# A two-layer graph kernel: each edge gathers x and both edge sums of its dst node and works out x1 itself, and the dense node stage runs beside gathers and scatters

## The diff under test

- `agg_src`, `x` and `agg_dst` become the three 64-wide parts of the rows of one `table` (N + spare rows, 192 wide). Scatters of the sums stage go to row `3 * node + part`, for which one operation more works out the target. The table is cleared in rows of 64 floats at a stride of 192: the first part ahead of the first scatter, the third beside the 12 shared steps. In the sums stage `x + b2` is also written to the middle part, `same` of chain s is stored to memory (`same_kept`), and `acc` is cleared. `b2` in x is made up for in the bias (`b1x`).
- Dense and edge stage become one loop of 98 steps. In a step GpSimd gathers four tiles of 192-wide rows and scatters the messages of six steps before. The other engines put three quads of tiles through the dense layers: one of the gathered edge rows, two of a chunk of 8 x 128 nodes. For the edges x1 goes on to the message, with Wq and Wk folded into one matrix, so that z = x1 Wq Wk^T. For the nodes x1 is kept: the first 32 chunks in the core (`held`), the others in memory.
- VectorE does both layernorms with their last multiplication (GpSimd's before) and the sum of the two edge sums. `same` is read back and no longer computed twice.
- The last stage adds `x1` to `acc` on GpSimd and takes 50 chunks of at most 16 x 128 nodes.

The diff, cut to its core:

```diff
+    ROW = 3 * F
+    RP = 792
+    ZR = RP // (2 * SHARED)
+    table = nc.dram_tensor("table", (NT, ROW), F32).ap()
+    sums = table.rearrange("n (s f) -> (n s) f", f=F)
...
             def clear_sums(part, first, runs, zeroed):
+                place = table.rearrange("(p r) w -> p r w", p=P)[:, bass.ds(first, runs), part * F:(part + 1) * F]
+                sp.dma_start(place, zeros[:, 0:F].unsqueeze(1).to_broadcast([P, runs, F])).then_inc(zeroed, 16)
...
             sp.wait_ge(S["zero_made"], 1)
-            clear(agg_src, 0, ZR // 2, S["src_zeroed"])
+            clear_sums(0, 0, RP // 2, S["as_zeroed"])
...
+            clear_sums(0, RP // 2, RP // 2, S["as_zeroed"])
...
+            def sums_step(i, off):
+                load_attr(i, off + 2)
+                load_x(i, off + 1)
+                store_x(i, off - 1)
+                store_same(i, off - 1)
             def shared_step(i, off):
+                sums_step(i, off)
                 reuse(sp, chain[1]["scatter"], 16 * G * k)
-                clear(agg_dst, 2 * k, 1, S["dst_zeroed"])
+                clear_sums(2, 2 * ZR * k, ZR, S["ad_zeroed"])
                 sp.wait_ge(chain[0]["scatter"], 16 * G * k + 16 * G)
-                clear(agg_dst, 2 * k + 1, 1, S["dst_zeroed"])
+                clear_sums(2, 2 * ZR * k + ZR, ZR, S["ad_zeroed"])
...
+            def nodes_step(i, off, stores=True):      # SyncE: node rows, same, x1
+                    reuse(sp, S["res"], quad_of(k - 4, 3))
+                    sp.dma_start(nin[off % 4][0:rows(k), :], nodes_of(table, k)).then_inc(node_in[off % 4], 16)
...
+            def edges_step(i, off):                   # GpSimd
+                    pool.wait_ge(S["gidx"], k + 1)
+                    reuse(pool, S["res"], quad_of(k - 4, 1))
+                if exists(at(i, off - LAG)[0]):
+                    scatter(2, acc, 0, i, off - LAG)
+                if exists(k):
+                    gather(i, off)                    # now rows of 192
...
+            def both_step(i, off):                    # ScalarE
+                copy_turned(i, off, 0)
+                copy_turned_x1(i, off - 2)
+                relu(i, off - 1, 2)
+                copy_turned(i, off, 1)
+                square("e_", i, off - 1)
+                relu(i, off, 0)
+                root("e_", i, off - 1)
+                copy_turned(i, off, 2)
+                relu(i, off, 1)
+                square("n_", i, off - 1)
+                copy_message(i, off - 3)
+                root("n_", i, off - 1)
+                stage_gidx(i, off + 3)
...
+            def both_step(i, off):                    # TensorE
+                    pe.wait_ge(S["e_x1"], k + 1)      # k = step - 2
...
+                turn(i, off, 0)
+                turn_x1(i, off - 2)
+                project(i, off - 1, 0)
+                hidden(i, off - 1, 2)
+                turn(i, off, 1)
+                project(i, off - 1, 1)
+                hidden(i, off, 0)
+                project_edges(i, off - 2)
+                sum_messages(i, off - 3)
+                turn(i, off, 2)
+                project(i, off - 1, 2)
+                hidden(i, off, 1)
...
+            def both_step(i, off, kept=False):        # VectorE
+                add_residual(i, off - 1, 0)
+                deviate("e_", i, off - 1)
+                add_sums("e_", i, off + 1)
+                add_sums("n_", i, off + 1)
+                sum_squares("e_", i, off - 1)
+                add_residual(i, off - 1, 1)
+                add_residual(i, off - 1, 2)
+                deviate("n_", i, off - 1)
+                normalize("e_", i, off - 1)
+                message(i, off - 2)
+                sum_squares("n_", i, off - 1)
+                split_message(i, off - 2)
+                normalize("n_", i, off - 1, kept)
```

More of the change, by code:

```diff
@@ L114, in for_chains, with views @@
             return [slots_of(make, f"{name}{c}_", *args, slots=slots) for c in "sd"]
+        def views(tile, n, w):
+            return [tile[:, k * w:(k + 1) * w] for k in range(n)]
         zeros = sb("zeros", [P, ZW])
@@ new lines, in build @@
+        qk = sb("qk", [P, G * F])
+        alpha = sb("alpha", [P, G * HEADS])
+        alpha_w = sb("alpha_w", [P, G * HEADS])
+        msg = sb("msg", [P, G * F])
+        acc_in, x1_in = views(node_rows, 4, JL * F), views(edge_rows, 4, JL * F)
+        sq_last = [node_rows[:, (4 + s) * JL * F:(5 + s) * JL * F] for s in range(2)]
+        y_last = views(node_out, 4, JL * F)
+        total_l = slots_of(sb, "total_l", [P, JL])
+        sqsum_l = slots_of(sb, "sqsum_l", [P, JL])
+        std_l = slots_of(sb, "std_l", [P, JL])
@@ L220, in build @@
         chain = [{n: sem(f"{n}_{c}") for n in
-                  ("col", "row", "same", "moved", "target", "sum", "pay", "scatter", "landed")}
+                  ("col", "row", "same", "moved", "node", "target", "sum", "pay", "scatter", "landed")}
                  for c in ("s1", "d1", "s2")]
         block = ctx.enter_context(nc.Block())
[L226 to L241, removed]
+        def all_sums_landed(eng):
+            eng.wait_ge(chain[0]["scatter"], 16 * (TL + 1))
+            eng.wait_ge(chain[1]["scatter"], 16 * (TL + 1))
+            for s in range(2):
+                eng.wait_ge(x_stored[s], 16 * ((SB - s) // 2 + 1))
@@ new lines, in _ @@
+            clear_acc(PIECES - 1)
+            for k in range(SB // 4 * 4 - 4, SB + 2):
+                sums_step(0, k)
+            all_sums_landed(sp)
+            sp.wait_ge(chain[0]["sum"], SB + 1)
+            for s in range(4):
+                sp.wait_ge(same_stored[s], 16 * ((SB - s) // 4 + 1))
+            def nodes_step(i, off, stores=True):
+                k, s = at(i, off)
+                if exists(k):
+                    reuse(sp, S["res"], quad_of(k - 4, 3))
+                    sp.dma_start(nin[off % 4][0:rows(k), :], nodes_of(table, k)).then_inc(node_in[off % 4], 16)
+                    reuse(sp, chain[2]["sum"], k - 3)
+                    w = tiles(k) * (tiles(k) + 1) // 2 * P
+                    sp.dma_start(same[0][off % 4][:, 0:w], same_kept[bass.ds(k * P, P), 0:w]).then_inc(
+                        same_in[off % 4], 16)
+                k = at(i, off - 4)[0]
+                if exists(k) and stores and not (isinstance(k, int) and k < HELD):
+                    sp.wait_ge(S["n_x1"], k + 1)
+                    sp.dma_start(nodes_of(x1, k), x1n[off % 4][0:rows(k), :]).then_inc(x1_stored[off % 4], 16)
@@ new lines, in _, with load_last @@
+            with sp.Fori(HELD // 4 + 1, SB // 4) as i:
+                for n in range(4):
+                    nodes_step(i, n)
+            for k in range(SB // 4 * 4, SB + 5):
+                nodes_step(0, k)
+            sp.wait_ge(chain[2]["scatter"], 16 * (TL + 1))
+            sp.wait_ge(S["n_x1"], SB + 1)
+            for s in range(4):
+                sp.wait_ge(x1_stored[s], 16 * ((SB - s) // 4 + 1 - HELD // 4))
+            def load_last(i, off, kept=False):
+                f, s = at(i, off)
+                n, c = last_size(f)
+                reuse(sp, S["f_out"], f - 3)
+                sp.dma_start(acc_in[off % 4][0:n, 0:c * F], last_nodes(acc, f)).then_inc(f_in[off % 4], 16)
+                if not kept:
+                    reuse(sp, S["f_add"], f - 3)
+                    sp.dma_start(x1_in[off % 4][0:n, 0:c * F], last_nodes(x1, f)).then_inc(f_in[off % 4], 16)
@@ L332, in _ @@
             for n in range(8):
-                load_acc(0, n)
-            with sp.Fori(2, LCHUNKS // 4) as i:
+                load_last(0, n, kept=True)
+            with sp.Fori(2, HELD // 8) as i:
                 for n in range(4):
-                    load_acc(i, n)
-            for q in range(LCHUNKS // 4 * 4, LCHUNKS + 1):
-                load_acc(0, q)
+                    load_last(i, n, kept=True)
+            with sp.Fori(HELD // 8, CH // 4) as i:
+                for n in range(4):
+                    load_last(i, n)
@@ L340, in _ @@
+            for f in range(CH // 4 * 4, CH + 2):
+                load_last(0, f)
             for s in range(4):
-                sp.wait_ge(f_stored[s], 16 * ((LCHUNKS - s) // 4 + 1))
+                sp.wait_ge(f_stored[s], 16 * ((CH + 1 - s) // 4 + 1))
         @block.gpsimd
@@ new lines, in _, with add_last @@
+            for n in range(8):
+                edges_step(0, n)
+            with pool.Fori(2, SB // 4) as i:
+                for n in range(4):
+                    edges_step(i, n)
+            for k in range(SB // 4 * 4, SB + LAG + 1):
+                edges_step(0, k)
+            def add_last(i, off, kept=False):
+                f, s = at(i, off)
+                n, c = last_size(f)
+                before = HELD // 8
+                m = i + off // 4 + 1
+                pool.wait_ge(f_in[off % 4], 16 * m if kept else 16 * before + 32 * (m - before))
+                if kept:
+                    other = held[0:n, bass.ds(f * JL * F, JL * F)]
+                else:
```

(187 more changed lines are left out.)

927 lines of the change are left out of this document (438 added, 489 removed).

## The program it belongs to

```python
agg = zeros.at[src].add(edge_attr).at[dst].add(edge_attr)
h   = relu(concatenate([x, agg], axis=1) @ W1 + b1)           # W1: 128 x 128
x1  = layernorm(x + h @ W2 + b2)                              # W2: 128 x 64
q, k, v = x1 by Wq, Wk, Wv in 4 heads of 16
alpha = (q[dst] * k[dst]).sum(-1) / sqrt(16) * edge_weight * edge_weight_n2
out = layernorm(x1 + segment_sum(alpha * v[dst], src))
```

## Baseline

| what | value |
|---|---|
| time, median of 3 | 3503.75 us (3503.59 to 3507.87) |
| profiled execution: its span | 3503.4 us |
| GpSimd (POOL) busy | 2768.1 us, 79% |
| VectorE (DVE) busy | 1619.2 us, 46% |
| TensorE matmul (PE) busy | 1511.3 us, 43% |
| ScalarE (ACT) busy | 633.8 us, 18% |
| DMA | 272,477 packets, 296.26 MB, mean 85 GB/s |

### One profiled run, no edit

One profiled execution on the slowest core, in us unless ns is written; L12 is line 12 of the kernel. 1 busy time (PEld: TensorE's weight loads), 2 busy tenths in 40 slices (PEclk: granted clock), 3 DMA queues, 4 the chain that ended last, 5 costly groups with the idle time before them and its releaser, 6 DMA issues. The chain is left out here.

```text
span 3503.4 us, 45313 instructions
## 1 busy us (share of the span) xinstructions
PE 1511.3 (43%) x13974; PEld 1298.4 (37%) x13974; DVE 1619.2 (46%) x4840; ACT 633.8 (18%) x1596; POOL 2768.1 (79%) x1890
## 2 busy tenths in 40 slices
PE   1324333333333333308999954444444444444000
PEld 1223333333333333307888743333434333343000
DVE  2334334443444334416777744444444443444598
ACT  0000000000000000006777711111111111111122
POOL 1667888888888888887888778888888888888798
PEclk8555555555555555559999955555555555555555
DMA  8554333333333333338888622222222222222465
GB/s 339 131 131 77 26 27 27 27 27 27 27 27 25 26 27 27 26 18 295 305 309 306 241 28 21 21 21 21 20 21 21 21 21 21 21 20 21 141 247 203
DMA packets 272477, 296.26 MB, mean 85 GB/s; under 512 B 186720, under 2 KB 200048, under 8 KB 266304
## 3 DMA queue, kind: packets, MB, share of 16 engines
q0 software_dynamic: 181424, 51.34, 20.8%
q1 hardware_dynamic: 61888, 167.62, 13.9%
q10 hardware_dynamic: 29136, 76.96, 5.6%
HBM read 128.94 MB, written 166.83 MB: 84 GB/s over the span
## 5 line engine op out<-in xcount | busy, mean ns | idle before, releaser
L367 POOL DMA_INDIRECT agg_src<-pays,targets x391 | 608.5, 1556 | 214.2 <-issue 117.8
L367 POOL DMA_INDIRECT acc<-pays,targets x391 | 616.6, 1577 | 129.4 <-issue 126.3
L693 PE MATMUL pair<-ident,cols 128*128 128x128 f32 x782 | 214.1, 429 | 1081.7 <-DMA xg<-x,gidx 671.2
L367 POOL DMA_INDIRECT agg_dst<-payd,targetd x343 | 531.2, 1549 | 104.6 <-issue 104.6
L878 DVE SCALAR_TENSOR_TENSOR sames<-pair,cols,earlier 128x128 bf16<-128x128 f32 (+3 forms) x782 | 383.1, 546 | 426.7 <-PE pair L693 426.7
L693 PEld LDWEIGHTS pair<-ident,cols 128*128 128x128 f32 x782 | 139.1, 217 | 1130.7 <-issue 830.7
L446 POOL DMA_INDIRECT xg<-x,gidx x391 | 390.8, 1000 | 121.9 <-issue 101.5
L708 PE MATMUL pair<-parts,sames 128*128 128x64 bf16 x5856 | 344.7, 240 | 271.5 <-issue 212.8
L708 PEld LDWEIGHTS pair<-parts,sames 128*128 128x128 bf16 x5856 | 330.1, 130 | 319.1 <-issue 300.0
L708 PE MATMUL pair<-parts,samed 128*128 128x64 bf16 x2928 | 172.2, 240 | 314.9 <-DVE samed L878 314.6
L708 PEld LDWEIGHTS pair<-parts,samed 128*128 128x128 bf16 x2928 | 156.9, 130 | 330.3 <-DVE samed L878 329.9
(11 more groups left out here) (71 smaller groups left out, 2684.1 us busy)
## 6 DMA issues: line engine op xcount, KB each, us to landing
agg_src<-zeros SPq DMA_DIRECT2D x2, 12564.0 KB, 34.3
agg_dst<-zeros SPq DMA_DIRECT2D x24, 1047.0 KB
x_and_out<-in_x SPq DMA_DIRECT2D x78, 320.0 KB, 3.1
sums_in<-agg_src SPq DMA_DIRECT2D x78, 320.0 KB, 3.5
sums_in<-agg_dst SPq DMA_DIRECT2D x78, 320.0 KB, 3.9
x<-y_out ACTq DMA_DIRECT2D x78, 320.0 KB, 2.4
acc<-y_out ACTq DMA_DIRECT2D x78, 320.0 KB, 2.8
sums_in<-acc SPq DMA_DIRECT2D x39, 640.0 KB, 3.8
```

The costliest lines, as they stand in the source:

```text
L367: nc.gpsimd.indirect_dma_start(dest[:, :], bass.IndirectOffsetOnAxis(ap=target[c][off % 4][:, g:g + 1], axis=0), pay[c][off % 4][:, g * F: ...
L693: last = nc.tensor.transpose(row_ps[c][s][:, g * P:(g + 1) * P], col[c][off % 4][:, g:g + 1].to_broadcast([P, P]), ident[:, :])
```

## A guess before measuring

The prediction took GpSimd's queue to bound the kernel from end to end. From 3504 us it took 350 for the merged stage and added 90 and 80 for clearings and 40 for the last stage: 3364 us, range 3220 to 3640 us.

## On the chip

New time over old: 0.9753, so faster.

The changed kernel takes 3417.93 us (median of four, 3416.92 to 3420.7) against 3504.55 us before (median of four): a ratio of 0.9753, 95% interval 0.9739 to 0.9767, so 2.5% faster. The profiled execution spans 3415.2 us.

What follows compares the result with a forecast made beforehand.

Steps and rivals of the forecast that it cites:

- its sum: Whole kernel: 3504 - 350 (merged stage) + 90 (first clearing) + 80 (second clearing) + 40 (last stage) = 3364 us.
- The likeliest case: Whole kernel: 3365 us predicted, range 3220 to 3640 us; faster by over 0.2% given 0.74.
- the last stage has 50 chunks for 40 and a second load: 40 us more: Last stage: more chunks and a second load add 40 us.
- the forecast of 350 us: Dense and edge stage merged: 13 us a step plus fill and drain, 1335 us where 1685 us stood.
- The 60 us for filling and draining: Merged stage: filling and draining a pipeline six steps deep adds 60 us to its steps.
- the rival that could take over: Merged stage: VectorE's 23 operations take about 10.2 us a step, with gaps 11 to 12 us; no separate chance.
- The first clearing: Before the first scatter: 101,376 writes of 256 bytes at 25 ns take 158 us, 90 us more.
- The way to the other side: Clearing writes at 75 ns: first clearing 475 us, shared steps over 40 us each, kernel about 3880 us; slower given 0.23.
- The second clearing, 80 us: Beside the twelve shared steps of the sums stage: clearing in 256-byte writes costs 80 us more.

## Afterwards

### Why the prediction was right in direction, and where its sum failed

The time came out faster, as forecast, at 3417.9 us where the sum gave 3364 us. The likeliest case was missed by 54 us, and that it was no more is partly luck. One term of the sum was 138 us too small (the last stage) and a loss of 22 us was missing (the later steps of the sums). Three terms erred the other way: the merged stage gained 28 us more than forecast, and the two clearings cost 32 and 48 us less.

**The main cause.** The dense stage no longer stands in the line. It took 445 us between the sums and the edge stage, and the merged stage takes 1323 us where the edge stage alone took 1256 us: 378 us gained on that stretch. The reason is that GpSimd's eight indirect DMA instructions set the step in both kernels (12.8 us before, 13.2 us after) and TensorE, ScalarE and VectorE had the time left over. With the node side of the dense work cut to a quarter or less (VectorE's last multiplication left whole), the merged stage gained only 44 us of its 1323 us, 42 us of it in shorter GpSimd instructions. Of the 378 us, 178 us were then lost in the last stage and 112 us on clearing and the sums stage, which leaves the 88 us of the profile.

**The step that failed: "the last stage has 50 chunks for 40 and a second load: 40 us more".** It became 178 us longer. The prediction counted chunks and bytes, and gave no term to a wait between engines. Before, GpSimd folded the next chunk before it scaled an old one, and VectorE ran without gaps at 5.4 us a chunk of 1280 elements a partition. In the changed order GpSimd adds the present chunk, which VectorE waits for, and then waits itself for a reciprocal that VectorE does last in its step, after the present chunk's three large operations. The result is 8.08 us for 1024 elements, with the engines busy 51% and 46%. When only the order of VectorE's and ScalarE's operations was turned round, a chunk took 5.52 us, the last stage 286 us instead of 405 us, and the whole kernel 3291.7 us, 6.0% faster than before instead of 2.5%. So the circle of waits is 120 us of the 178 us. The 59 us left are what the forecast of 40 us for more chunks and a second load should be held against; part of them is VectorE's deviation, which takes 2.00 us beside GpSimd's addition and 1.23 us alone. The lost look-ahead stood in the full diff and could have been read there without a trace.

**The merged stage: right.** 13 us a step was forecast and 13.2 us measured; 1335 us were forecast for the stage and 1323 us measured. Of the 28 us gained beyond the forecast of 350 us, 16 us come from the old side: dense and edge stage took 1701 us together, not 1685 us. VectorE was put at 10.2 us of operations and has 9.2 us (350 us in the 38 steps from 2000 to 2500 us). TensorE was put at 10 to 11 us at full clock and has 10.7 us at a granted clock of 0.89. The 60 us for filling and draining were about 30 us (1323 us less 98 times 13.2 us). VectorE was named as the rival that could take over, at 11 to 12 us with its gaps. With one message scatter for four GpSimd idles 5.3 us a step, and the step still takes 12.2 us. So the change used up nearly all of the room there was.

**The first clearing: right mechanism, wrong size.** A 256-byte clearing write was put at 25 ns of a DMA engine, between the prices of a gathered and a scattered row. By this window of the kernel after (DMA share 0.97 at 219 GB/s, so 855 writes a microsecond on 16 engines) it is 18 ns:

```profile
10.00:60.00 50.00, 1.00 (x4) 0.67 (x4) 0.00 (x0) 1.28 (x1) 0.00 (x0) 1.00 0.97 219
```

So the first scatter is 58 us late and not 90 us. The same clearing added to the kernel before cost 121 us. The way to the other side, a clearing write as dear as a scattered row at 75 ns, is out. The Trainium skill, "DMA: Bandwidth & Descriptors", section "Specifications", asks for at least 512 bytes in a transfer for full rate. The trace agrees in direction: 219 GB/s in 256-byte rows against 368 GB/s in long runs.

**The second clearing, 80 us: too much for what it named.** The shared steps lost 32 us, 26 us of it in longer gaps between GpSimd's scatters (77 us before, 103 us after); what lengthened them was not taken apart. Another 22 us (17 us in three runs that leave these steps alone) were lost where nothing had been forecast, in the 86 other steps. The first chain's 343 scatters there take 1614 ns for 1557 ns, which makes 20 us. By the timeline of the kernel after, 75 of them start while VectorE adds `b2` to x, an operation of 0.69 us that the kernel before has not, and these take 1.82 us; all the others take 1.55 us, as before. So the 20 us go with that operation; no run took it out to isolate it.

### What to carry to other kernels

When one engine's instructions set the pace of a stage and the rest idles half the time, a stage that the idle engines can do alone may be laid beside it at little cost: here the step went from 12.8 to 13.2 us. First count what the fullest of them will have in a step, waits in their fixed order included: here only 1 us in 13 was left. When a loop of several engines is rewritten, walk round it once. For each wait ask whether what it waits for is the first or the last thing that the other engine does in its step; two engines at about 50% busy that name each other in the waits are the sign of a circle, and moving the old chunk's operation ahead of the new chunk's may open it. A look-ahead of one chunk on either engine hides such an order, as it did in the kernel before; whoever removes it has to look at the other engine's order again. An interleaved layout that makes one gather of three saves instructions, but it also cuts every bulk access to one of its parts into short rows.

### What the hardware showed beyond that

- The indirect gather's cost to GpSimd hardly depends on the width of the row: 1.00 us for 128 rows of 256 bytes, 1.03 us for 128 rows of 768 bytes, and 1.007 us with the node side of the dense work cut down.
- VectorE's operation on two tiles in the core takes 1.23 us beside an idle GpSimd and 2.00 us in the mean beside GpSimd's addition, while the reductions in the same stretch keep their 1.21 us. The Trainium skill, "SBUF — State Buffer", section "SBUF: two separate sides", tells of a port pair held by one of the two engines for a whole instruction, where VectorE reads two inputs and GpSimd reads too. The trace agrees in kind: GpSimd's addition ends 1.03 us after the operation's start, and 1.03 + 1.23 us is 2.26 us, where 2.10 us were taken. The last stage of the kernel before shows it in both directions: VectorE's deviation (3354.12 to 3357.16 us) ends 1.34 us after GpSimd's scaling, and GpSimd's fold of 640 elements (2.80 us) ends 1.41 us after the deviation.
- Indirect DMA instructions of GpSimd became longer when the other engines had more to do: a scatter 1.585 us with the node side cut down, 1.668 us with all of it, a gather 1.007 and 1.031 us. Most of it falls on scatters that start while VectorE runs a two-input operation of 128x512 elements in the core (0.69 us): 1.96 us for 1.58 us in the merged stage, 1.82 us for 1.55 us in the sums stage. Scatters during which that operation only begins are not longer (1.57 and 1.55 us).
- TensorE's granted clock, a mean over a stretch between its two levels (0.5 is 1.2 GHz, 1.0 is 2.4 GHz), was 0.58 in the edge stage, where it was busy 45% of the time, and 0.87 in the merged stage at 80%; with the node side cut down, at 67%, it was 0.70.
